# First section of a conditional attention layer: turned x1 by matmul, half of wo and the load of wq's first block moved

### What is the reference?

```python
# layer 1: weights[conditions] is 64 x 64 for each batch
x = x + einsum('bct,bcd->bdt', x, weights[conditions])
# layer 2
q = proj(x, Wq); k = proj(x, Wk); v = proj(x, Wv)      # 'bsd,ed->bse', 16 heads of 32
q = q * minimum(precision, 4.0)
scores = einsum('bhqd,bhkd->bhqk', q, k) / sqrt(32)     # causal mask below
out = einsum('bhqk,bhkd->bhqd', softmax(scores), v)
x = x + einsum('bsd,ed->bse', out, Wo)
```

### What does the change do?

In group 0 x1 is made a second time, turned: a matmul with x as the stationary operand and the gathered weight as the moving one writes 64 columns of the transposed x1 at once, 16 matmuls for each half of the group (`turned_layer_0`), into `av` for the first half and into `score` for the second. The transposes of x1 from SBUF are gone. The untransposed x1, which the residual needs, is made by `half_layer(0)` between the turned halves and by `half_layer(1)` behind the second half of `first_q`. wq's first block is loaded behind all of x from another queue, and its transposes stand between the two parts of the second turned half. The further weights are loaded once a gathered weight has landed. wo's blocks 2 and 3 are turned in section 1. The warm-up matmuls are 26 of 32 by 64 in place of 14 of 128 by 128. The mask is copied later by VectorE, all gathered weights of group 1 are loaded by GpSimd, the first moves of the probabilities are issued by ScalarE, V's last block of group 0 is copied by ScalarE, and the loops of ScalarE and VectorE over the groups are unrolled.

```diff
     FIRST = {"wq0": 0, "wq1": 1, "q0": 0, "wk0": 3, "q1": 2, "wk1": 1, "k0": 0, "wq2": 3, "k1": 2, "wq3": 1, "q2": 0,
-             "wk2": 3, "q3": 2, "wk3": 1, "k2": 0, "k3": 2, "wo0": 3, "v0": 0, "wo1": 1, "v1": 2, "wo2": 3, "v2": 0,
-             "wo3": 2, "v3": 1}
+             "wk2": 3, "q3": 2, "wk3": 1, "k2": 0, "k3": 2, "wo0": 3, "v0": 0, "wo1": 1, "v1": 2, "v2": 0, "v3": 1,
+             "wo2": 2, "wo3": 3}
     STEADY = {f: n % 2 for n, f in enumerate("q0 k0 q1 k1 q2 k2 q3 k3 v0 v1 v2 v3 o0 o1 o2 o3".split())}
...
     W0_SP, W0_ACT, W0_POOL = (2, 4), (0, 1, 6), (3, 5, 7)
-    W1_SP, W1_POOL = (0, 1, 2, 3), (4, 5, 6, 7)
...
+        def x1T_bank_0(p):
+
+            return (av, score)[p // 2][:, p // 2 * 2 + p % 2, :]
+
         full = [sem(f"full{b}") for b in range(BANKS)]
...
         x0_loaded = [sem(f"x0_loaded{a}") for a in range(2)]
-        w1_loaded = {b: sem(f"w1_loaded{b}") for b in W1_POOL}
+        w1_loaded = {b: sem(f"w1_loaded{b}") for b in range(GB)}
         wv_turned = sem("wv_turned")
...
+        def move_prob_on(engine):
+            for b2 in range(2):
+                q0, q1 = b2 * HALF, b2 * HALF + B32
+                engine.dma_start(probT[q0:q0 + B32, :, 2, :], probT[q1:q1 + B32, :, 1, :]).then_inc(probT_moved, 16)
+                engine.dma_start(probT[q0:q0 + B32, :, 0, :], probT[q0:q0 + B32, :, 1, :]).then_inc(probT_moved, 16)
+
         block = ctx.enter_context(nc.Block())
...
                 sp.wait_ge(turned, g * C + 2 * n + 2)
-                for b2 in range(2):
-                    q0, q1 = b2 * HALF, b2 * HALF + B32
-                    sp.dma_start(probT[q0:q0 + B32, :, 2, :], probT[q1:q1 + B32, :, 1, :]).then_inc(probT_moved, 16)
-                    sp.dma_start(probT[q0:q0 + B32, :, 0, :], probT[q0:q0 + B32, :, 1, :]).then_inc(probT_moved, 16)
+                move_prob_on(sp)
...
             sp.dma_start(x_sb[0:HALF, 1], x_v[0, 0, :, 1]).then_inc(x0_loaded[1], 16)
+            sp.dma_start(raw["wq"][:, 0], w_chunks["wq"][:, 0]).then_inc(wq_loaded[0], 16)
             sp.dma_start(beta[:, :], precision.rearrange("b o -> o b").to_broadcast([P, B])).then_inc(beta_loaded, 16)
+
+            sp.wait_ge(w0_loaded[W0_SP[-1]], 16)
             sp.dma_start(raw["wq"][:, 1], w_chunks["wq"][:, 1]).then_inc(wq_loaded[1], 16)
...
                     load_x(1)
-                    load_w(1, W1_SP, [w_loaded] * GB)
                     sp.dma_start(raw["wo"], w_chunks["wo"]).then_inc(raw_loaded["wo"], 16)
...
                     load_x(2)
-                    load_w(2, range(1), [w_loaded] * GB)
-                    move_x1T(1, range(R - 1))
-                    move_prob(0, 0)
-                    move_x1T(1, range(R - 1, R))
-                    load_w(2, range(1, GB), [w_loaded] * GB)
+                    move_x1T(1)
+                    load_w(2, range(GB), [w_loaded] * GB)
                     return
...
             pool.wait_ge(layer_full, 2)
-            for b in W1_POOL:
+            for b in range(GB):
                 load_one_w(pool, 1, b, w1_loaded[b])
...
         def _(act):
-            act.dma_start(raw["wq"][:, 0], w_chunks["wq"][:, 0]).then_inc(wq_loaded[0], 16)
             act.dma_start(x_sb[HALF:P, 0], x_v[0, 1, :, 0]).then_inc(x0_loaded[0], 16)
...
             def x1T_high_0(p):
-                act.wait_ge(x1_0_full, p + 1)
-                copy(x1T_h[:, :, p * P:(p + 1) * P], av[:, p % 2, :].rearrange("q (c t) -> q c t", c=C)
+                act.wait_ge(x1_0_full, p // 2 + 1)
+                copy(x1T_h[:, :, p * P:(p + 1) * P], x1T_bank_0(p).rearrange("q (c t) -> q c t", c=C)
                      ).then_inc(x1T_high, 1)
...
-            def x1T_hi(g, c, after=None):
+            def x1T_hi(g, c):
                 if c == 0:
-                    if after is not None:
-
-                        act.wait_ge(full[after.bank("v3")], after.filled("v3"))
                     act.wait_ge(x1T_moved, g * (16 * R * R))
...
                 weight_high(sec, "wk", 0)
+                x1_copy(0, 0, 2)
                 weight_high(sec, "wk", 1)
...
                 weight_high(sec, "wo", 1)
+                act.wait_ge(probT_zero, 1)
+                act.wait_ge(turned, 2)
+                move_prob_on(act)
                 v_copy(sec, 1)
-                weight_high(sec, "wo", 2)
                 exp(0, 2)
                 v_copy(sec, 2)
-                weight_high(sec, "wo", 3)
+                v_copy(sec, 3)
+                for c in range(C):
+                    x1T_hi(1, c)
                 exp(0, 3)
-                for c in range(C):
-                    x1T_hi(1, c, section_first)
...
                 k_copy(sec, 0)
+                if g == 1:
+                    weight_high(section_first, "wo", 2)
+                    weight_high(section_first, "wo", 3)
                 k_copy(sec, 1)
...
-            weight_high(section_first, "wq", 0)
-            x1_copy(0, 0, 0)
             x1T_high_0(0)
             x1T_high_0(1)
-            x1_copy(0, 0, 2)
+            x1_copy(0, 0, 0)
+            weight_high(section_first, "wq", 0)
             x1T_high_0(2)
...
             first_section(section_first)
-            with act.Fori(1, G - GENS, GENS) as g:
-                for i in range(GENS):
-                    section(steady(g + i), (1 + i) % GENS)
+            for g in range(1, G - 1):
+                section(steady(g), g % GENS)
             section(section_last, (G - 1) % GENS)
...
                 nc.vector.tensor_tensor(x1T_l[:, :, p * P:(p + 1) * P],
-                                        av[:, p % 2, :].rearrange("q (c t) -> q c t", c=C),
+                                        x1T_bank_0(p).rearrange("q (c t) -> q c t", c=C),
                                         x1T_h[:, :, p * P:(p + 1) * P].bitcast(F32), ALU.subtract
...
                 if isinstance(g, int) and g == 1:
-                    for b in W1_POOL:
+                    for b in range(GB):
                         dve.wait_ge(w1_loaded[b], 16)
-                dve.wait_ge(w_loaded, g * (16 * GB) - 16 * len(W1_POOL))
+                else:
+                    dve.wait_ge(w_loaded, (g - 1) * (16 * GB))
                 nc.vector.tensor_tensor(w_sb[:].rearrange("q a m d -> q (a m) d"),
...
-            def last_v(sec):
-                dve.wait_ge(full[sec.bank("v3")], sec.filled("v3"))
-                nc.vector.tensor_copy(V[:, 3, :], bank_of(sec, "v3")).then_inc(emptied[sec.bank("v3")], 1)
-
             def mask_scores(g, c):
...
                 q_scale(sec, 0)
+                x1_copy_0(3)
                 turn_wv(0)
...
                 weight_low(sec, "wq", 3)
+                dve.wait_ge(tri_ready, 1)
+                nc.vector.tensor_copy(mask[0:HALF, :], tri[0:HALF, 0:HALF]).then_inc(mask_ready, 1)
+                nc.vector.tensor_copy(mask[HALF:P, :], tri[HALF:P, HALF:P]).then_inc(mask_ready, 1)
                 add_eye(1)
                 q_scale(sec, 2)
+                dve.wait_ge(mask_ready, 2)
                 mask_scores(0, 0)
...
                 max_rows(0, 3)
-                weight_low(sec, "wo", 2)
                 sum_rows(0, 2)
-                weight_low(sec, "wo", 3)
-                last_v(sec)
                 for c in range(C):
...
                 attn_lo(g - 1, 1)
-                if not sec.last:
+                if g == 1:
+                    weight_low(section_first, "wo", 2)
+                elif not sec.last:
                     add_eye(g + 1)
                 q_scale(sec, 1)
+                if g == 1:
+                    weight_low(section_first, "wo", 3)
+                    add_eye(2)
                 attn_lo(g - 1, 2)
...
             nc.vector.tensor_copy(eye[HALF:P, :], ident[HALF:P, HALF:P]).then_inc(eye_ready, 1)
-            dve.wait_ge(tri_ready, 1)
-            nc.vector.tensor_copy(mask[0:HALF, :], tri[0:HALF, 0:HALF]).then_inc(mask_ready, 1)
-            nc.vector.tensor_copy(mask[HALF:P, :], tri[HALF:P, HALF:P]).then_inc(mask_ready, 1)
             dve.wait_ge(eye_ready, 2)
             add_eye_0(0)
-            weight_low(section_first, "wq", 0)
             add_eye_0(1)
-            x1_copy_0(1)
             x1T_low_0(0)
             x1T_low_0(1)
-            x1_copy_0(3)
+            weight_low(section_first, "wq", 0)
             x1T_low_0(2)
             x1T_low_0(3)
+            x1_copy_0(1)
             weight_low(section_first, "wq", 1)
...
             nc.vector.tensor_scalar(beta[:, :], beta[:, :], BETA_MAX, None, ALU.min).then_inc(beta_ready, 1)
-            dve.wait_ge(mask_ready, 2)
             dve.wait_ge(beta_ready, 1)
             first_section(section_first)
-            with dve.Fori(1, G - GENS, GENS) as g:
-                for i in range(GENS):
-                    section(steady(g + i), (1 + i) % GENS)
+            for g in range(1, G - 1):
+                section(steady(g), g % GENS)
             section(section_last, (G - 1) % GENS)
...
-            def first_layer_0(a):
+            def turned_layer_0(a):
```

(53 more changed lines are left out.)

### What does the profiler show before the change?

One profiled execution on the slowest core, in us unless ns is written; L12 is line 12 of the kernel. 1 busy time (PEld: TensorE's weight loads), 2 busy tenths in 40 slices (PEclk: granted clock), 3 DMA queues, 4 the chain that ended last, 5 costly groups with the idle time before them and its releaser, 6 DMA issues.

```text
span 443.6 us, 13487 instructions
## 1 busy us (share of the span) xinstructions
PE 435.1 (98%) x5876; PEld 349.7 (79%) x5876; DVE 282.9 (64%) x354; ACT 129.5 (29%) x207; POOL 129.9 (29%) x80
## 2 busy tenths in 40 slices
PE   7899999999999999999999999999999999999997
PEld 6787776888878888788887888788887788888876
DVE  2739995588537865378635885468844686457742
ACT  2327353134132331324113340313413232123300
POOL 3103450165003630056200670017500463015600
PEclk9999999999999999999999999999999999999999
DMA  6964422433233332414324241243320313200242
GB/s 188 313 184 104 110 47 52 105 79 93 84 85 67 94 117 72 100 41 105 106 50 103 61 114 72 49 108 88 105 79 20 80 39 98 74 3 1 73 121 95
DMA packets 40059, 39.70 MB, mean 89 GB/s; under 512 B 9042, under 2 KB 25794, under 8 KB 40002
## 3 DMA queue, kind: packets, MB, share of 16 engines
q1 hardware_dynamic: 39106, 37.90, 32.4%
q10 hardware_dynamic: 672, 0.84, 0.7%
q0 software_dynamic: 224, 0.12, 0.1%
HBM read 13.66 MB, written 8.39 MB: 50 GB/s over the span
## 4 chain that ended last, share of the span: by engine, by line
PE 91%; DVE 3%; POOL 1%; ACT 1%; DMA 1%; ACTq 1%; issue 1%; DVEq 0%
PE work L811 54%; PE work L852 19%; PE score L894 5%; PE av L911 5%; PE score L774 3%; PE av L811 2%; DMA w_sb<-in_L_cond_weights_dram 1%; POOL prob L339 1%; PE work L824 1%; ACT x L372 1%; DVE rowmax L584 1%; DVE turned_x L552 1%; DVE prob L577 1%; POOL prob L334 0%; DVE wvT_l L525 0%
## 5 line engine op out<-in xcount | busy, mean ns | idle before, releaser
L334 POOL TENSOR_TENSOR prob<-prob,rowmax 128x1024 f32<-128x1024 f32 x32 | 61.4, 1920 | 249.2 <-DVE rowmax L584 249.2
L339 POOL TENSOR_TENSOR prob<-prob,rowinv 128x1024 f32<-128x1024 f32 x32 | 62.9, 1965 | 28.6 <-DVE rowinv L590 28.5
L588 DVE TENSOR_REDUCE rowsum<-prob 128x16 f32<-128x1024 f32 x32 | 39.0, 1218 | 22.6 <-ACT prob L418 22.6
L811 PE MATMUL work<-wvT_h,x1T_l 128*128 128x512 f32 x124 | 49.3, 398 | 0.2 <-DVE wvT_l L525 0.2
L577 DVE TENSOR_TENSOR prob<-score,mask 128x1024 f32<-128x1024 f32 x32 | 38.6, 1210 | 16.4 <-PE score L894 16.4
L372 ACT ACTIVATE KT<-work 128x512 f32<-128x512 f32 x30 | 17.9, 598 | 104.6 <-PE work L811 104.0
L811 PE MATMUL work<-wvT_h,x1T_h 128*128 128x512 f32 x124 | 48.4, 390 | 0.0
L811 PE MATMUL work<-wvT_l,x1T_h 128*128 128x512 f32 x124 | 48.3, 390 | 0.0
L811 PE MATMUL work<-x1T_h,wqT_l 128*128 128x512 f32 x116 | 47.5, 410 | 0.3 <-DVE x1T_l L557 0.3
L811 PE MATMUL work<-x1T_h,wkT_l 128*128 128x512 f32 x120 | 47.0, 392 | 0.0
L811 PE MATMUL work<-x1T_l,wkT_h 128*128 128x512 f32 x120 | 46.7, 389 | 0.0
(11 more groups left out here) (124 smaller groups left out, 679.4 us busy)
## 6 DMA issues: line engine op xcount, KB each, us to landing
probT<-probT SPq DMA_DIRECT2D x64, 128.0 KB, 2.3
out_dram<-x SPq DMA_DIRECT2D x31, 256.0 KB, 2.0
x_sb<-in_x_dram SPq DMA_DIRECT2D x30, 256.0 KB, 4.5
x1T<-turned_x SPq DMA_DIRECT2D x112, 64.0 KB
prob<-in_L_cond_Wk_dram SPq DMA_DIRECT2D x2, 512.0 KB, 7.2
x<-in_L_cond_Wv_dram SPq DMA_DIRECT2D x1, 1024.0 KB, 7.2
x<-in_L_cond_Wo_dram SPq DMA_DIRECT2D x1, 1024.0 KB, 6.2
attnT_h<-V SPq DMA_DIRECT2D x16, 64.0 KB, 2.6
```

The costliest lines, as they stand in the source:

```text
L334: nc.gpsimd.tensor_tensor(prob[:, c], prob[:, c], broadcast(rowmax, c), ALU.subtract).then_inc(shifted, 1)
L339: nc.gpsimd.tensor_tensor(prob[:, c], prob[:, c], broadcast(rowinv, c), ALU.mult).then_inc(normed, 1)
L588: nc.vector.reduce_sum(rowsum[:, c, :], prob[:, c], AX_X).then_inc(summed, 1)
L811: last = nc.tensor.matmul(bank, left[a](c), right[b](c), start=(n == 0), stop=(n == 3 * C - 1))
```

### How long did it take before?

| | |
|---|---|
| time, median of 3 | 445.5 us (444.74 to 445.85) |
| the profiled execution, its time | 445.32 us |
| the profiled execution, its span | 443.6 us |
| TensorE busy | 435.1 us, 98% |
| VectorE busy | 282.9 us, 64% |
| ScalarE busy | 129.5 us, 29% |
| GpSimd busy | 129.9 us, 29% |
| granted TensorE clock, mean | 1.000 |

### What happened to the run time?

New time over old: 1.013, so slower.

The changed kernel took 450.93 us, median of 4 runs (449.34 to 452.98), against 445.24 us of the kernel before. The ratio is 1.013, with a 95% interval of 1.0104 to 1.0155: 5.7 us slower. The profiled execution took 451.86 us, with a span of 450.2 us, and its mean granted TensorE clock was 0.988, where before had 1.000. All four runs of the changed kernel lay under full clock (0.988, 0.989, 0.996, 0.996). In what follows medians are over all runs, while the ratios leave out three runs (two of the kernel with an own buffer for the gathers, one of the kernel with its loads held) that were over 1.5% above the fastest of their kernel, and a ratio need not be the quotient of two medians.

A forecast was written before the change was run, and what follows sets the result against it. TensorE, busy 98% of the span, was taken as the bound. First Q product 1.6 us earlier, less about 1 us for the half layer, plus perhaps 0.2 us from a shorter wait: -0.8 us, 444.7 us, range 443.2 to 446.2.

The forecast's parts named there:

- layer 1: At the start of group 0: with the mask moved away it starts at 7.8 us, 0.9 us earlier.
- moving half of wo: wo's transposes, partly turned in section 1 instead of section 0: they only move, with no cost put on them.
- The second gathered weights: Ahead of VectorE's second addition, held until 10.73 us before: they move forward with fewer bytes ahead.
- The half layer behind the first Q product: Second half layer, now behind the first Q product's start: costs about 1 us against the gain, leaving 0.6 us.
- The sum up to the first Q product: Chain from layer 1 to the first Q product: that product starts at about 13.3 us, 1.6 us earlier.
- the first turned half: Behind the start of layer 1: 16 small matmuls making turned x1, 1.6 to 2.3 us.
- the half layer: Between the two turned halves: half of layer 1, 1.09 us or a little less.
- the second turned half: Ahead of the first Q product: about 2 us, with wq's transposes inside.
- a low clock: After the smaller warm-up, with stationary loads pacing turned matmuls over 3 us a half and late wq: about 447.2 us.

### Why was the prediction wrong?

The prediction said 444.7 us, a little faster: layer 1 would start earlier, the turned matmuls would shorten the chain to the first Q product by 1.6 us, one half layer of about 1 us would move behind that product, and moving half of wo would cost nothing. Measured were 450.93 us against 445.24 us.

**The main cause.** The change turns a TensorE that hardly waited into one that waits for data at several places in the first 75 us, and the gaps lower its clock. The waits are for the second lot of gathered weights, at the start; for what was queued behind the second half layer, the loads of group 1; and for the attention output ahead of wo's third block. With the first gap filled and the other two waits removed, the loss is gone. The gathers of group 1 in a buffer of their own gave 450.14 us; with all of wo turned in section 0 as well (and V's last copy and the first moves of probabilities as before) 447.53 us; with seven matmuls that nobody reads in the remaining gap 445.55 us, 0.9998 (0.9981 to 1.0016) of the kernel before. More than half of the loss stays without any fall of the clock: with the change as it is and only the first gap filled, the two runs at full clock still took 449.05 and 449.65 us, and in the profiled run with the weight loads held back until the gathers had landed, at full clock throughout, the span was 3.9 us longer than before while TensorE was busy for only 0.3 us more (435.4 us).

**Which steps failed.** Three did. The second gathered weights were to arrive earlier and arrived later. The half layer behind the first Q product was counted at its own 1 us, and not with the loads that wait for it. Moving half of wo was put at nothing.

**The sum up to the first Q product.** It was forecast at 13.3 us and came at 15.38. Layer 1 was forecast to start at 7.8 us and started at 6.95, the first turned half was forecast at 1.6 to 2.3 us and took 2.00, the half layer 1.09 us as forecast. The step that failed is the second turned half. The prediction had the second gathers arrive earlier than at 10.73 us, "with fewer bytes ahead". They were there at 11.31 us, while their use moved from 12.27 us to about 10: TensorE stood idle for 1.68 us. In the kernel before the same gathers were nearly as late and cost almost nothing, since copies and transposes lay in between. When the bulk loads were held back until these gathers had landed, the addition still ran at 10.75 us, so the queue of loads made about 0.56 us of it; the rest of their lateness was not taken apart. The second turned half, with wq's transposes inside, was sized at about 2 us as well; from its start to the first Q product it took 3.73 us, partly at half clock, and 3.10 us at full clock, with the gap ahead of it filled.

**The clock.** The prediction named a low clock as the way to a slower kernel, and put it down to the smaller warm-up. The granted clock did fall, to 0.50 from 13.0 to 19.8 us and again from 67.6 to 71.0 us, which is 1.2 of 2.4 GHz. But the small warm-up doesn't bring it down by itself: with the old, larger matmuls none of four runs was at full clock (450.49 us), and with the small ones twelve of twelve were, once the gap behind them was filled and the later waits were gone. What the engine did before each fall was to stand idle, for 1.68 us up to 11.65 us before the first and for 1.82 us up to 67.03 us before the second. The Trainium skill, in "TensorE: Matmul & The Clock Gate", Part 1, says that the activity gate follows how busy the engine has lately been and knows a half and a full rate only; the trace agrees, 1.00 and 0.50 are the levels of its stretches. The same page of the Trainium skill says that the warm-up differs between runs of one kernel with the phase of the gate. The spread here fits that, though no run shows the phase: of the kernel with a gap of 1.4 us left in its profile, eight of twelve runs had a lowered mean clock (447.1 to 450.6 us) and four had not (444.6 to 445.8 us). A gap of that length isn't the only way either: the kernel before, in whose profile no wait behind the one for the identity is over 0.8 us, was short of full clock in 5 of the 53 runs that stood beside the experiments.

**The half layer behind the first Q product.** Its own cost was sized right, 1.09 us. Missed was what hangs on it. SyncE and GpSimd wait for both half layers before they overwrite x and the gathered weights, and this signal moved from about 13.4 to 22.4 us. GpSimd then issued eight gathers, one each 1.1 to 1.6 us, the last at 32.11 us. VectorE's addition for group 1 ran at 38.00 us and not at 29.84, the mask of the first scores stood behind it, and TensorE waited 1.4 us ahead of layer 1 of group 1. With the turned start alone, where SyncE issues half of the gathers, the moves of wv came so late that TensorE waited 4.9 us for wk's last block.

**Moving half of wo.** "Only moves" was wrong. In section 1 wo's third block needs a bank that holds attention output. VectorE frees it behind a row sum, two turns of probabilities and a scaling of Q. The wait was 0.4 us in the profile of the change, where the second low clock had stretched the Q product ahead of it to 4.45 us (2.77 at full clock), and 1.7 to 1.9 us in the five profiled kernels that kept the move and ran that stretch at full clock. With wo's half back in section 0, together with V's last copy and the first moves, the time fell from 450.14 to 447.53 us.

**Why repairs gave so little one by one.** With wo, V's last copy, the first moves and the sharing of the gathers put back, the kernel took 450.76 us; with the start put back, but not the mask's later copy, 451.09; with the whole change 450.93. Filling the first gap moved the first Q product from 15.38 to 14.81 us and kept the clock up, for 0.6 us in the median, as the waits for the mask of the first scores, for the low part of the next group's turned x1 (`x1T_l`) and for the low part of the attention output (`attnT_l`) came to 1.8, 1.7 and 1.9 us. Each wait absorbs what is gained ahead of it.

**What stays open.** In the change, TensorE also stood for 1.82 us within the first attention product, put down to "issue" (time in which it waited for nothing that the profile shows); a gap of that kind was 1.5 us with the weight loads held back and 0.9 us with only the own buffer added, and there was none there in the other six kernels. The kernel before has such gaps of 0.3 to 1.0 us only between the weight loads of layer 1 of group 2, where TensorE's matmuls hardly stop. No run isolated it. The three kernels with this gap don't wait for `x1T_l` behind it, while the three others that kept the moved half of wo wait 1.3 to 1.7 us for it at that place; so most of the gap's time may have been a wait without it, which no run shows directly. It isn't shown either why one run loses its clock in a gap and the next doesn't, nor which of the parts that went back together with wo (the moves of the probabilities, V's last copy, the order of ScalarE's exponentials) has what share of the 2.6 us.

### What carries over to other kernels?

Before moving work to a later place on the busiest engine, list who waits for its semaphore, not only what it costs: here 1.09 us of matmuls held back the loads of x and of the gathered weights of the next group by 9 us. When a chain gets shorter, take the arrival times of what it needs from the trace, and expect the next late input to end the wait. A gap on TensorE is to be priced twice, with its own length and with the half clock that may follow; where it can't be removed, matmuls that nobody reads can hold the clock at no cost in data.

### What did the runs show of the hardware?

- In six of the nine profiled kernels with parts of the change, idle time of TensorE of 1.3 to 1.9 us, once of 4.9 us, was followed by a granted clock of 0.50 for 3.4 to 6.8 us. Two others had gaps of 1.5 to 2.2 us and stayed at 1.00 throughout. Filling a gap of 1.4 us brought the runs at full clock from 4 of 12 to 12 of 12, and the ratio to the kernel before from 1.0033 to 0.9998.
- A matmul with a stationary operand of 64 by 128 and 64 moving columns, in float32 and in pairs on two halves of the rows, took 0.12 us of TensorE: 2.00 us for 16 at full clock, and 1.97 us for only 8 at half clock.
- GpSimd issued a gather of 16 KB whose address it reads from memory about every 1.13 us, SyncE one about every 1.06 us (4.26 us for four), and they landed 1.9 to 7.5 us later.
